# Top-two routing moved from one block behind the loop into the loop, and rows scattered per expert

## What was changed

The routing is done for one tile at a time in the loop. VectorE takes the largest eight of a tile's 16 probabilities and their indices, makes one-hot rows of the first two, and TensorE adds up, for each row, how many earlier rows chose the same expert (five small bf16 products into ringC, a new use CNT of that bank). That number plus the start of the expert's room (4352 rows for each expert in DRAM) is the row to which GpSimd scatters h by two indirect transfers per tile. h has two buffers. SyncE writes zeros to an area behind the rooms and to a block of zeros at the start of the kernel, and copies 256 rows of zeros to the end of each expert's rows when all tiles but the last have been counted. Each slot of the expert stage is then loaded by one plain transfer from an address in a register. The loop has one more step of lag for all computing and a second for scatters, the order of the work on each engine is new, and GpSimd's loop, and the expert loops of SyncE, TensorE and VectorE, are unrolled. A table of the slots is built behind the loop, the first 16 slots ahead of the others.

```diff
-LAGS = 4
-LEAD = 6
-
-
-C_USES = (("K1", 1), ("XT", 1), ("Q", 1), ("V0", 1), ("V1", 1), ("K0", 0))
-B_USES = (("O1", 4), ("O0", 4), ("WO", 4), ("QK", 3), ("TK", 3), ("TQ", 3), ("HT", 4), ("MIX", 3), ("GU", 4), ("RT", 4), ("ST", 4), ("VP", 3), ("PT1", 3), ("Y", 4), ("PT0", 3), ("NT", 2))
-S_USES = (("R0", 2), ("R1", 2), ("C0", 2), ("C1", 2), ("SS", 3), ("KT", 1))
-O_USES = (("MT", 2), ("PV0", 2), ("PV1", 2), ("X1", 2), ("QT", 1))
+LAGS = 6
+LEAD = 8
+
+
+C_USES = (("K1", 2), ("XT", 2), ("Q", 2), ("V0", 2), ("CNT", 5), ("V1", 2), ("K0", 1))
+B_USES = (("NT", 4), ("O0", 5), ("O1", 5), ("WO", 5), ("QK", 4), ("TQ", 4), ("TK", 4), ("MIX", 4), ("HT", 5), ("RT", 5), ("GU", 5), ("ST", 5), ("VP", 4), ("Y", 5), ("PT0", 4), ("PT1", 4))
+S_USES = (("R0", 3), ("R1", 3), ("C0", 3), ("C1", 3), ("SS", 4), ("KT", 2))
+O_USES = (("MT", 3), ("PV0", 3), ("PV1", 3), ("X1", 3), ("QT", 2))
...
-        h = sb("h", [P, DIM])
+        h = sb("h", [P, 2, DIM])
...
+        rows_d = nc.dram_tensor("rows_by_expert", ((E * ROOM + E * P), DIM), F32, kind="Internal").ap()
+        zeros_d = nc.dram_tensor("zeros", (2 * P, DIM), F32, kind="Internal").ap()
...
-            def store_rows(b, p):
-                sp.wait_ge(ev["h_ready"].sem, ev["h_ready"].of(b))
-                sp.dma_start(block_of(rows_t, b), h[:, :]).then_inc(h_out, 16)
+            def clear_rows():
+
+                sp.wait_ge(setup_dve, 1)
+                sp.dma_start(zeros_d.rearrange("(p q) d -> p q d", q=2), h[:, :, :]).then_inc(zeros_out, 16)
+                for n in range(E // 2):
+                    at = E * ROOM + 2 * n * P
+                    sp.dma_start(rows_d[at:at + 2 * P, :].rearrange("(p q) d -> p q d", q=2), h[:, :, :]).then_inc(zeros_out, 16)
+
+            def pad_experts():
+
+                sp.wait_ge(zeros_out, 16 * (1 + E // 2))
+                sp.wait_ge(pads_known, 1)
+                for e in range(E):
+                    sp.reg_load(row_at[e % DEEP], pad_at[0:1, e:e + 1])
+                    at = sp.snap(row_at[e % DEEP], min_val=0, max_val=E * ROOM - 2 * P)
+                    sp.dma_start(rows_d[bass.ds(at, 2 * P), :], zeros_d[:, :]).then_inc(pads_out, 16)
...
             def step(s, odd):
-                on(s, odd, 0, load_rows)
-                on(s, odd, 4, store_rows)
+                if isinstance(s, int) and s == TILES - 1 + 5:
+                    pad_experts()
                 on(s, odd, 0, load_context)
-                on(s, odd, 4, store_base)
+                on(s, odd, 1, load_rows)
+                on(s, odd, 5, store_base)
+            row_at = [sp.alloc_register(f"row_at{c}") for c in range(DEEP)]
             load_cross_weights()
+            clear_rows()
             tiles(sp, step)
...
+            def load_slot(j):
+                c = j % DEEP
+                sp.wait_ge(slots_known, 1 if j < FIRST_SLOTS else 2)
+                if j >= DEEP:
+                    sp.wait_ge(ev["rows_turned"].sem, ev["rows_turned"].of(j - DEEP))
+                sp.reg_load(row_at[0], rows_at_i[0:1, j:j + 1])
+                at = sp.snap(row_at[0], min_val=0, max_val=E * ROOM + (E - 1) * P)
+                sp.dma_start(xg[:, c, :], rows_d[bass.ds(at, P), :]).then_inc(rows_in[c], 16)
+
+            def store_y(j):
+                c = j % DEEP
                 sp.wait_ge(ev["y_ready"].sem, ev["y_ready"].of(j))
-                sp.dma_start(block_of(y_t, j), y[:, c, :]).then_inc(y_out[c], 16)
-            rounds(sp, SLOTS, store_y)
+                sp.dma_start(y_d[j * P:(j + 1) * P, :], y[:, c, :]).then_inc(y_out[c], 16)
+
+            sp.wait_ge(pads_out, 16 * E)
+            for p in range(2):
+                sp.wait_ge(scattered[p], 16 * TILES)
+            for j in range(SLOTS + 2 * DEEP):
+                if j < SLOTS:
+                    load_slot(j)
+                if j >= 2 * DEEP:
+                    store_y(j - 2 * DEEP)
...
+            def counts(d, p):
+
+                claim(pe, C_USES, C_BANKS, "CNT", d)
+                pe.wait_ge(ev["sel_ready"].sem, ev["sel_ready"].of(d))
+                ranks = [(before16[:, :], hot16[:, 0, :]), (before16[:, :], hot16[:, 1, :]), (ones16[:, :], earlier16[:, 0, :]),
+                         (ones16[:, :], earlier16[:, 1, :]), (ones16[0:1, :], room16[0:1, :])]
+                for n, (left, right) in enumerate(ranks):
+                    mm = pe.matmul(ringC[:, 0:E], left, right, start=(n == 0), stop=(n == 4))
+                if isinstance(d, int) and d >= TILES - 2:
+                    totals = [(ones16[:, :], t[:, k, :]) for t in (hot16, earlier16) for k in range(2)]
+                    for n, (left, right) in enumerate(totals):
+                        mm = pe.matmul(ringC[:, E:2 * E], left, right, start=(n == 0), stop=(n == 3))
+                mm.then_inc(full["CNT"].sem, 1)
...
+                on(s, odd, 3, rough_scores, 0)
+                on(s, odd, 4, self_rows_turned)
+                on(s, odd, 5, self_weighted, 0)
+                on(s, odd, 5, self_weighted, 1)
+                on(s, odd, 2, context_product, "K1", 1, 0)
+                on(s, odd, 5, self_output)
+                on(s, odd, 4, self_qk)
+                on(s, odd, 3, rough_scores, 1)
+                on(s, odd, 2, rows_turned)
+                on(s, odd, 2, query_product)
+                on(s, odd, 4, heads_turned, "TQ", 0)
+                on(s, odd, 4, heads_turned, "TK", 1)
+                on(s, odd, 3, maxima_turned)
+                on(s, odd, 4, self_mix)
+                on(s, odd, 5, ffn_rows_turned)
+                on(s, odd, 3, scores, 0)
+                on(s, odd, 5, route)
+                on(s, odd, 5, gate_and_up)
+                on(s, odd, 3, weighted, 0)
+                on(s, odd, 3, scores, 1)
+                on(s, odd, 3, weighted, 1)
+                on(s, odd, 5, gated_turned)
+                on(s, odd, 2, context_product, "V0", 0, 1)
+                on(s, odd, 4, self_scores)
+                on(s, odd, 3, weighted, 2)
+                on(s, odd, 4, self_values)
+                on(s, odd, 3, weighted, 3)
+                on(s, odd, 2, keys_turned)
+                on(s, odd, 5, counts)
+                on(s, odd, 3, cross_output)
+                on(s, odd, 2, context_product, "V1", 1, 1)
+                on(s, odd, 5, down)
+                on(s, odd, 2, queries_turned)
+                on(s, odd, 4, probs_turned, 0)
+                on(s, odd, 4, probs_turned, 1)
+                on(s, odd, 1, context_product, "K0", 0, 0)
...
-            pe.wait_ge(sel_ready, 1)
-            pe.matmul(bank(0)[:, 0:TILES * E], before[:, :], sel, start=True, stop=True)
-            pe.matmul(bank(1)[:, 0:TILES * E], ones[:, :], sel, start=True, stop=True).then_inc(counted, 1)
-
-            pe.wait_ge(positions_ready, 1)
-            for h0 in range(0, SLOTS // HD):
-                pe.matmul(bank(2)[:, h0 * HD:(h0 + 1) * HD], ones[:, :], v2[:, h0, 0, HD:2 * HD], start=(h0 == 0), stop=False,
-                          skip_group_check=True)
-
-            def place(t, c, n):
-                pe.wait_ge(ev["hot_ready"].sem, ev["hot_ready"].of(t))
-                for k in range(2):
-                    q = 2 * c + k
-                    mm = pe.matmul(bank(2)[:, 0:SLOTS], at_slot[:, q, :], at_column[:, q, :], start=False, stop=False,
-                                   skip_group_check=True)
-                mm.then_inc(ev["hot_used"].sem, 1)
-            rounds(pe, TILES, place)
-            pe.matmul(bank(2)[:, 0:HD], ones[:, :], v2[:, 0, 0, HD:2 * HD], start=False, stop=True, skip_group_check=True).then_inc(ids_summed, 1)
...
+            pe.wait_ge(slots_known, 1)
             pe.wait_ge(weights_set, 3)
-            rounds(pe, SLOTS, expert, 3)
+            for j in range(SLOTS + 3):
+                if j == FIRST_SLOTS:
+                    pe.wait_ge(slots_known, 2)
+                expert(j, j % DEEP, j // DEEP)
...
+            def routing_exponential(d, p):
+                act.wait_ge(ev["below_ready"].sem, ev["below_ready"].of(d))
+                freed(act, ev["sel_ready"], d)
+                act.activation(prob[:, :], below[:, :], ACT.Exp).then_inc(ev["prob_ready"].sem, 1)
...
+            def rows_scattered(d, p, k):
+
+                if k == 0:
+                    pool.wait_ge(ev["pos_ready"].sem, ev["pos_ready"].of(d))
+                if d == TILES - 1 and k == 0:
+                    pool.wait_ge(pads_out, 16 * E)
+                pool.indirect_dma_start(out=rows_d[:, :], out_offset=bass.IndirectOffsetOnAxis(ap=pos_u[:, 2 * d + k:2 * d + k + 1], axis=0),
+                                        in_=h[:, p, :], in_offset=None).then_inc(scattered[p], 16)
...
-            pool.wait_ge(ids_ready, 1)
-            pool.wait_ge(h_out, 16 * TILES)
-
-            for j in range(SLOTS):
-                c = j % DEEP
-                if j >= DEEP:
-                    pool.wait_ge(rows_in[c], 16 * (j // DEEP))
```

(243 more changed lines are left out.)

194 lines of the change are left out of this document (30 added, 164 removed).

## The program it belongs to

```python
x = x + xattn(layernorm(x), ctx)        # 16 heads, keys and queries normalised per head
x = x + attn(layernorm(x))              # causal, 16 heads, scores plus lambda * tanh(Q) J tanh(K)
h = layernorm(x)                        # 4096 rows of 256
shared = silu(h @ shared_gate_w) * (h @ shared_up_w) @ shared_down_w
router_probs = softmax(h @ router_w)    # 16 experts
topk_probs, topk_idx = top_k(router_probs, 2)
# for each expert e, weighted by the token's probability where e is one of its two:
inter = silu(h @ gate_w[e]) * (h @ up_w[e])
routed += inter @ down_w[e] * coeff[:, e]
out = x + routed + shared
```

## Where the time went without the edit

| what | value |
|---|---|
| median of three runs | 1490.79 us (1490.62 to 1496.05) |
| the profiled execution | 1490.18 us, span 1488.4 us |
| PE busy | 1260.7 us, 85% of the span |
| DVE busy | 989.3 us, 66% |
| ACT busy | 668.1 us, 45% |
| POOL busy | 438.1 us, 29% |
| mean granted TensorE clock | 0.922 |

### One profiled run, no edit

One profiled execution on the slowest core, in us unless ns is written; L12 is line 12 of the kernel. 1 busy time (PEld: TensorE's weight loads), 2 busy tenths in 40 slices (PEclk: granted clock), 3 DMA queues, 4 the chain that ended last, 5 costly groups with the idle time before them and its releaser, 6 DMA issues.

```text
span 1488.4 us, 56188 instructions
## 1 busy us (share of the span) xinstructions
PE 1260.7 (85%) x22760; PEld 1036.9 (70%) x22761; DVE 989.3 (66%) x2206; ACT 668.1 (45%) x1234; POOL 438.1 (29%) x436
## 2 busy tenths in 40 slices
PE   3599999999999999999999999999997628999500
PEld 3577878777878777878787777787786418888300
DVE  5557777777777777777777776777765286555333
ACT  0245555555555555555555555555554200444200
POOL 1212222223222222232222222323211001555476
PEclk7789999999999999999999999999999755999855
DMA  4600001000110000000100111000000000555676
GB/s 144 194 20 24 27 28 31 27 27 27 35 41 28 27 28 27 27 27 27 31 27 27 30 33 40 27 27 27 28 10 13 11 4 24 153 159 154 140 201 185
DMA packets 67119, 80.73 MB, mean 54 GB/s; under 512 B 8176, under 2 KB 59504, under 8 KB 66928
## 3 DMA queue, kind: packets, MB, share of 16 engines
q1 hardware_dynamic: 60016, 58.84, 12.6%
q0 software_dynamic: 6912, 18.88, 5.2%
HBM read 54.62 MB, written 23.07 MB: 52 GB/s over the span
## 4 chain that ended last, share of the span: by engine, by line
PE 63%; DVE 16%; issue 9%; POOL 5%; DMA 5%; ACT 2%; SPq 1%; DVEq 0%; POOLq 0%; ACTq 0%
PE ringB L434 12%; PE ringC L445 12%; PE oA L527 6%; PE banksS L510 5%; PE banksS L727 5%; PE banksS L474 4%; POOL pt L996 4%; DMA ct_in<-in_ctxT 3%; DVE mx L1120 3%; PE ringB L608 2%; PE oA L434 2%; PE ringB L594 2%; PE banksS L700 2%; DVE mx L1166 2%; DVE sc L1172 2%
## 5 line engine op out<-in xcount | busy, mean ns | idle before, releaser
L804 ACT ACTIVATE pt<-banksS 128x1024 f32<-128x1024 f32 x128 | 127.7, 1024 | 119.5 <-PE banksS L510 112.8
L445 PE MATMUL ringC<-wx_kv,ct 128*128 128x256 f32 x512 | 158.5, 310 | 12.3 <-POOL ct_rest L951 7.8
L1120 DVE TENSOR_REDUCE mx<-banksS 128x8 f32<-128x2048 f32 x64 | 146.7, 2293 | 14.0 <-PE banksS L489 14.0
L951 POOL TENSOR_TENSOR ct_rest<-ct_in,ct 128x1024 fp32r<-128x1024 f32 x32 | 75.7, 2365 | 265.3 <-DVE ct L1064 265.3
L445 PE MATMUL ringC<-wx_kv_rest,ct 128*128 128x256 f32 x512 | 146.5, 286 | 0.0
L445 PE MATMUL ringC<-wx_kv,ct_rest 128*128 128x256 f32 x512 | 146.2, 285 | 0.0
L510 PE MATMUL banksS<-qT,kT 17*128 17x64 f32 x4096 | 133.5, 279 | 0.9 <-DVE qT L1125 0.9
L510 PEld LDWEIGHTS banksS<-qT,kT 17*128 17x128 f32 x4096 | 124.6, 192 | 8.0 <-issue 1.4
L956 POOL TENSOR_TENSOR sc<-sc,rz 128x1024 f32<-128x1024 f32 x32 | 61.0, 1906 | 199.1 <-DVE rz L1181 199.1
L445 PEld LDWEIGHTS ringC<-wx_kv,ct 128*128 128x128 f32 x512 | 99.1, 194 | 20.3 <-issue 8.5
L986 POOL DMA_INDIRECT pt<-normalised_rows,ids x80 | 75.9, 949 | 125.9 <-DVE ids L1345 70.9
(11 more groups left out here) (220 smaller groups left out, 2970.7 us busy)
## 6 DMA issues: line engine op xcount, KB each, us to landing
ct_in<-in_ctxT SPq DMA_DIRECT2D x64, 256.0 KB, 2.9
expert_rows<-kc SPq DMA_DIRECT2D x80, 128.0 KB, 1.8
xt<-in_x SPq DMA_DIRECT2D x32, 128.0 KB, 2.0
normalised_rows<-h SPq DMA_DIRECT2D x32, 128.0 KB, 1.8
rows_without_experts<-base SPq DMA_DIRECT2D x32, 128.0 KB, 1.7
kT<-rows_without_experts SPq DMA_DIRECT2D x32, 128.0 KB, 3.1
out<-ksq SPq DMA_DIRECT2D x32, 128.0 KB, 2.6
w_down<-in_e_down SPq DMA_DIRECT2D x1, 2048.0 KB, 10.8
```

The source lines that it names most:

```text
L445: mm = pe.matmul(ringC[:, half * DIM:(half + 1) * DIM], left[:, p, k, j // 2, (j % 2) * P:(j % 2 + 1) * P], right[:, k, part * DIM:(part + ...
L804: act.activation(pt[:, g, :, :, :, :].rearrange("p i q c n -> p i (q c n)"), banksS[:, :, g * 256:(g + 1) * 256], ACT.Exp)\
L951: pool.tensor_tensor(ct_rest[:, p, :, :, :], ct_in[:, :, :, :], ct[:, p, :, :, :].bitcast(F32), ALU.subtract).then_inc(ev["ct_rest_ready"] ...
L1120: dve.tensor_reduce(mx[:, 2 * r:2 * r + 2, :, HD].rearrange("p q i -> p i q"), banksS[:, :, :].rearrange("p i (q m) -> p i q m", q=2), AX. ...
```

## Timing with the edit

Run time went up by 0.92%.

The changed kernel takes 1505.33 us (median of 10 runs, 1499.53 to 1511.79), the kernel before 1491.34 us beside it. The ratio is 1.0092, with a 95% interval of 1.0072 to 1.0113. The forecast was 1465 us, within 1438 to 1490.

What follows compares the result with a forecast made beforehand. TensorE was taken to set the loop's pace (busy 479.59 of 500 us), with only routing running behind the loop. The sum was 1490.8 - 51 + 11 + 16 - 2, about 1465 us, range 1438 to 1490.

Steps and rivals of the forecast that it cites:

- 51 us gained behind the loop: Between the loop's last product and the experts: some 65 us shrink to 14 us, as routing moves into the loop.
- 11 us paid at the start: Start of the kernel: clearing writes 2.4 MB ahead of the first context load, 13 us at 181 GB/s, entered as plus 11.
- 14 us in the loop: Inside the loop: 16 us for TensorE's five small products per tile over 32 tiles, minus 2 us for the new order.
- about a dozen small VectorE operations per tile fit into its idle quarter: Inside the loop: the added small VectorE operations use its idle time; with the new order taken as neutral, minus 2 us.
- the new order taken as neutral: Inside the loop: the new order of work, with one more step of lag, was taken as neutral, minus 2 us.
- The products for the counts: TensorE in the loop: five small bf16 products, 0.1 us each, 0.5 us per tile, 16 us over 32 tiles.
- The strongest way to the slower side: Loop: TensorE waits for the selection and VectorE's ringC read, 2.5 us per tile, 80 us, about 1530; slower overall 0.08.
- the sum: Whole kernel: 1490.8 - 51 + 11 + 16 - 2, about 1465 us; expert stage and combination taken as unchanged.
- a gap of 14 us: Behind the loop: last tile's chain 6 us, two scatters and a load about 3 us each, and the pads' wait.
- the right term: Start of the kernel: plus 11 us for the zeros written ahead of the first context load, where transfers are already dense.

## Looking back

### Why the prediction was wrong

**What was forecast and what came.** The forecast was 26 us faster: 51 us gained behind the loop, 11 us paid at the start, 14 us in the loop. The kernel became 14 us slower.

**The main cause.** In nearly every tile one VectorE add of 32 bf16 elements, new with the change, took 1.84 us instead of 0.17, because it starts beside GpSimd's 1.90 us product of the attention probabilities and ends with it. It stood ahead of the scaled queries, for which TensorE, the engine that sets the loop's pace (busy 466.9 of 500 us), then waited 1.2 to 1.4 us in 11 of 14 tiles; in the other three, where the add took 1.27 to 1.42 us, it waited 0.3 us or less. Moving this add and the 0.15 us cast behind it to after the scaled queries, with nothing else changed, brought the kernel from 1505.33 to 1464.20 us, and the 31 periods of the loop from 1109.4 to 1066.5 us, which is what they took before the change. The second cause is that x of the second tile was issued behind 6 MB of expert weights; putting x first, alone, brought 1487.17 us. With both the kernel takes 1443.57 us, 3.4% less than before the change.

**The step that failed in the loop** is "about a dozen small VectorE operations per tile fit into its idle quarter", with the new order taken as neutral. They do fit by size: all the added instructions but three take 0.07 to 0.24 us each. But the three that met GpSimd took 2.43, 1.84 and 0.50 us, and VectorE works its instructions off in order, so whatever stood behind them was late too. The loop cost 42.9 us more in 31 periods, not 14. Where VectorE next waits for TensorE is what tells these two waits apart. Behind the 2.43 us of the coefficients there was such a wait of 2.27 us, and removing that delay (with VectorE's busy time falling by 33 us in 500) left the kernel at 1508.60 us, inside the range of the changed kernel's own runs (1499.53 to 1511.79). Behind the 1.84 us of the add there was none before the scaled queries.

**It could have been read before.** The kernel before has the same thing, most clearly at one place. Groups of its VectorE by form, 600 to 1100 us (busy us, mean ns, idle before):

```profile
L1092 DVE TENSOR_SCALAR ss<-ss 128x80 f32<-128x80 f32 x14 | 17.1, 1222 | 1.3
```

and its timeline:

```profile
792.98 2.35 POOL L951 TENSOR_TENSOR ct_rest<-ct_in,ct 128x1024 fp32r<-128x1024 f32 x1 [7.94 <-DVE ct L1064]
794.18 1.21 DVE L1092 TENSOR_SCALAR ss<-ss 128x80 f32<-128x80 f32 x1
...
795.42 0.20 DVE L1094 TENSOR_SCALAR nt<-ss 128x80 int32<-128x80 int32 x1
```

The same operation on the same number of elements takes 1.21 us beside GpSimd's subtraction and 0.20 us behind it. The changed kernel has freed this one (202 ns) and made three new ones. The Trainium skill's page "SBUF — State Buffer", section "Who interferes with whom", says that VectorE and GpSimd share a pair of SBUF ports as an exclusive lock: when a GpSimd instruction meets a VectorE copy, cast or tensor_scalar in a 2-port mode, or one that reads SBUF meets a VectorE instruction with two SBUF inputs, whichever comes second waits until the other is done. The trace agrees in the cases shown here: the cast and the coefficients (one tensor from SBUF, in which mode the trace does not say; the coefficients' row starts 0.02 us ahead of the subtraction's, while GpSimd still scaled the keys), the add (two inputs in SBUF) and the scaled queries, which took 0.61 us with GpSimd's product still going and 0.43 us without. No run took GpSimd's work away with VectorE's order kept, so the lock itself is read from the ends that coincide.

**The products for the counts cost less than was put in.** They were put at 0.5 us per tile, 16 us in all, with 2 us taken off for the new order. From the start of the first to the end of the last the five take 0.36 us, and with the add moved away the loop that holds them takes as long as the loop before, so of these 14 us nothing is left in the total (what the products cost and what the new order gives were not measured apart). The strongest way to the slower side was said to be TensorE waiting for the selection and for the bank that the counts share (its 80 us, added to the sum, would make 1545 us, not the 1530 stated). TensorE waited for the selection only in the last tile (0.7 us), and for VectorE's read of the bank 1.9 us in 500: the slow side came by another road.

**Behind the loop the size was right, and what filled it was not.** It was said that routing would shrink to the last tile's chain, two scatters and a load, with a gap of 14 us. The block of routing is gone from there, and the gap from the loop's last product to the first expert product went from 67.5 to 14.2 us. But most of the last tile's chain ran ahead of that last product, and the rest of the gap is held by VectorE: 8.4 us for the table of the slots, which the sum did not price, and 2.30 us for the halving of w_down, which ended at 1276.47 us, with the first turned rows at 1276.71:

```profile
1265.96 0.96 POOL L1018 DMA_INDIRECT rows_by_expert<-h,pos_u  x1 [10.72 <-DMA rows_by_expert<-zeros]
...
1272.45 1.21 DVE L1378 TENSOR_REDUCE weights_at<-kT 1x64 f32<-1x1024 f32 x1
...
1274.17 2.29 DVE L1383 TENSOR_SCALAR w_down<-w_down 128x4096 f32<-128x4096 f32 x1
...
1276.71 1.23 PE L757 MATMUL banksS<-ident,pt 128*128 128x128 f32 x4 [11.38 <-DVE w_down L1383]
```

The pads held up the last scatter for 10.7 us, and the scatters and the load ran beside VectorE's work. That 14.2 came so near to 14 is luck. In the kernel before, the same halving ran at 1207.84 us, inside the routing block.

**At the start the right term stood for the wrong thing.** The zeros written first were to cost 11 us. They do put off the first load of the context, from 5.8 to 16.5 us, but with them still first and x ahead of the context the first maxima of the cross attention start at 58.05 us (and at 55.98 us with the add moved too), against 56.13 us before. What cost 20.6 us (78.61 to 58.05 us) was the place of the x load in SyncE's order, a line of the diff that the sum did not price. With x behind the weights VectorE waited 31.1 us for it, and all that follows in its order with it.

**What stays open.** TensorE's idle moments inside a group of small matmuls, 8.1 us in 500 under "issue", are new with the change (0.5 us before, when a wait for the gated rows took 6.3 us instead). Their cause is open; with the add moved away they are still 8.0 us, so they are no part of the 41 us. The 3 us by which the run with the coefficients moved is longer cannot be told from scatter. Moving the coefficients was tried only with the add still in its place: whether it gains once the add is out of the way is not known, for with both helpful moves the coefficients still take 2.43 us.

### What to carry to other kernels

Small instructions added to VectorE's idle time are not priced by their size alone: look at what GpSimd runs at the place where they will stand, and at what stands behind them before VectorE next waits anyway. A mean that is far above that of the same operation and shape elsewhere in the page is the sign of such a wait, and an end that coincides with that of GpSimd's row confirms it. When the loads of a step are put in a new order, look up which of them has one-off bulk loads hanging on it, since everything behind it in the queue starts after them (here x, issued at 69.13 instead of 33.17 us).

### What the runs showed of the hardware

- A tensor_scalar on 2 elements per partition took 2.43 us beside a GpSimd subtraction of 1024 elements and 0.22 us without it. The cast, the coefficients, the add and, in the kernel before, the tensor_scalar on 80 elements ended within 0.06 us of GpSimd's instruction, however small they were themselves.
- MAX8 and FIND_INDEX8 on 16 elements (one tensor from SBUF each), started while GpSimd scaled the keys (805.89 to 807.97 us), took 0.17 us each there, and 0.17 us also behind the loop; they did not wait, though the cast right behind them did (0.50 us, against 0.17 us).
- The GpSimd instructions beside which VectorE waited kept their length: 1896 ns for the product in the changed kernel and with the add moved away.
- Issuing one of the four gate and up loads of expert weights (1 MB each, in rows of 512 bytes) held SyncE's queue for 3.1 to 5.4 us, though the 2 MB of w_down ahead of them took 0.47 us to issue. A load of x took 3.46 us right behind them and 0.34 us where nothing was in front of it. The 6 MB kept the queue for 18 us. No run looked into what the issue waits for.
